# Key projections moved from a decoder's cross attention into its scan, and the side products of cross attention placed anew

**Trace summary.** The page is one execution under the profiler, slowest core; times in us unless marked ns, Lnnn a source line. Parts: engine busy times, 40 slices in busy tenths (PEclk is TensorE's granted clock), DMA queues, the critical chain, the costliest instruction groups (busy, mean ns, idle before and its releaser), DMA issues. The chain is left out here.

```text
span 2672.6 us, 49570 instructions
## 1 busy us (share of the span) xinstructions
PE 2288.4 (86%) x19682; PEld 1560.1 (58%) x19682; DVE 1747.9 (65%) x3198; ACT 1393.4 (52%) x2450; POOL 1151.9 (43%) x612
## 2 busy tenths in 40 slices
PE   5788878879876789999996899999978888788899
PEld 2455545546455434545453688999845455577557
DVE  2899999999999666887867431111336667466523
ACT  4677677667765266676756321111246666233331
POOL 2899999999999434343433102222220000200030
PEclk8988989889987799999998899999989999899999
DMA  5031130230331254344435324555220000200030
GB/s 219 2 134 64 71 135 35 93 142 2 126 119 56 72 141 93 77 97 81 93 73 120 111 92 172 185 187 178 91 76 1 1 1 1 93 11 2 1 112 32
DMA packets 125830, 226.79 MB, mean 85 GB/s; under 512 B 7617, under 2 KB 97217, under 8 KB 109473
## 3 DMA queue, kind: packets, MB, share of 16 engines
q1 hardware_dynamic: 121856, 213.39, 25.6%
q0 software_dynamic: 3744, 10.23, 1.1%
HBM read 201.18 MB, written 22.41 MB: 84 GB/s over the span
## 5 line engine op out<-in xcount | busy, mean ns | idle before, releaser
L213 POOL TENSOR_TENSOR m_h<-m_h,m_bc 128x1024 f32<-128x1024 f32 x256 | 608.6, 2397 | 47.1 <-DVE m_h L558 47.0
L558 DVE TENSOR_TENSOR_SCAN m_h<-m_da,m_h 128x1024 f32<-128x1024 f32 x256 | 577.2, 2273 | 10.5 <-ACT m_da L431 10.1
L431 ACT ACTIVATE m_da<-x_rows,m_a_neg 128x511 f32<-128x511 f32 x512 | 331.5, 681 | 154.8 <-DVE m_h L558 148.9
L977 POOL TENSOR_SCALAR c_pr<-c_pr,c_share 128x512 f32<-128x512 f32 x128 | 200.0, 1563 | 367.6 <-DVE c_share L1259 367.6
L290 PEld LDWEIGHTS m_psy<-m_ident,m_h 128*128 128x128 f32 x2048 | 269.5, 158 | 144.3 <-POOL m_h L213 72.7
L290 PE MATMUL m_psy<-m_ident,m_h 128*128 128x128 f32 x2048 | 307.2, 303 | 49.9 <-POOL m_h L213 49.6
L545 DVE TENSOR_TENSOR m_h<-m_dtx,m_bc 128x1024 f32<-128x1024 f32 x192 | 230.8, 1202 | 9.4 <-PE m_psy L290 5.3
L232 PE MATMUL m_rot<-early_ctx,early_w 128*128 128x512 f32 x240 | 144.4, 733 | 87.1 <-ACT m_gz L407 62.3
L1142 ACT ACTIVATE c_pr<-c_pr,c_low 128x512 f32<-128x512 f32 x256 | 180.9, 707 | 2.9 <-DVE c_low L1251 2.7
L1148 ACT ACTIVATE c_pr<-c_pr,c_share 128x512 f32<-128x512 f32 x128 | 92.4, 722 | 167.3 <-DVE c_share L1259 166.9
L1023 PE MATMUL c_psS<-c_kT,c_qT 64*128 64x512 f32 x512 | 151.2, 668 | 30.3 <-DVE c_low L1251 26.2
(11 more groups left out here) (400 smaller groups left out, 4055.4 us busy)
## 6 DMA issues: line engine op xcount, KB each, us to landing
m_bc<-bc_dram SPq DMA_DIRECT2D x32, 2048.0 KB, 8.8
e_up<-in_up SPq DMA_DIRECT2D x39, 1024.0 KB, 4.9
c_vr<-v_dram SPq DMA_DIRECT2D x128, 256.0 KB, 5.0
v_dram<-c_stage SPq DMA_DIRECT2D x32, 256.0 KB, 2.1
e_down<-in_down SPq DMA_DIRECT2D x8, 1024.0 KB, 11.5
e_down<-y_dram SPq DMA_DIRECT2D x8, 512.0 KB, 7.5
h_w<-in_w SPq DMA_DIRECT2D x2, 2048.0 KB, 13.7
early_w<-in_in_w SPq DMA_DIRECT2D x2, 1024.0 KB, 8.2
```

What stands on the lines that cost most here:

```text
L213: pool.tensor_tensor(hq, hq, bc[:, 1, NP * s:NP * (s + 1), :], ALU.mult).then_inc(p_ready, 1)
L431: ins = act.activation(da[:, n % 2, e, at:at + L - 1], dt[:, u, j, at:at + L - 1], ACT.Exp, scale=a_neg[:, u, j, NP * s + e:NP * s + e + 1])
L558: dve.tensor_tensor_scan(flat, decay, flat, 0.0, ALU.mult, ALU.add).then_inc(scanned, 1)
L977: pool.tensor_scalar(s, s, share[:, n % 3, 0:1], None, ALU.mult).then_inc(p_scaled[0], 1)
```

**Timings so far.**

| | us |
|---|---|
| median of 3 runs (2673.07 to 2675.93) | 2675.8 |
| profiled execution, its time | 2674.35 |
| profiled execution, its span | 2672.6 |
| TensorE matmul busy | 2288.4 (86%) |
| VectorE busy | 1747.9 (65%) |
| ScalarE busy | 1393.4 (52%) |
| GpSimd busy | 1151.9 (43%) |

**Reference program.**

```python
# scan (forward and backward direction summed), per batch
xi, z = split(x @ in_proj_w.T)                  # 512 inner features each
xc = silu(conv(xi, conv_w) + conv_b)            # four taps
dt, Bm, Cm = split(xc @ x_proj_w.T)
dt = softplus(dt @ dt_proj_w.T + dt_proj_b)
h[t] = exp(dt[t] * A) * h[t-1] + dt[t] * xc[t] * Bm[t]      # 16 states per feature
yo = ((sum over states of h * Cm) + xc * D) * silu(z) @ out_proj_w.T
# cross attention; the context does not depend on the scan
k, v = ctx @ w_k, ctx @ w_v                     # 16 heads x 64
q = x_normed @ w_q
o = softmax(q @ k.T / 8, masked) @ v
x = x_normed + layer_norm(o @ w_o + b_o + ctx)
```

**Change tried.** All 32 key projections (8 per batch) leave the cross attention stage. Each unit of the scan makes four of them, in slots 18, 23, 28 and 30 (18, 20, 22, 24 in the last unit), through the bank `rot`; ScalarE copies each to a staging tile four slots later, it is stored to memory, and cross attention loads it. To make room, the scan's input weights, taps and output weights are held for one direction at a time and loaded again for each unit. In cross attention, the query projections, output projections and most value projections now stand in even units; some value projections and the transposes of x stand in odd ones. Head outputs are kept in a ring of ten in place of eight, and VectorE's normalisation steps move to later units.

```diff
-        in_w = nxt.w
+        in_w = nxt.w[:, 0]
+        wk = nxt.w[:, 1]
         xp_w = sb("xp_w", [P, 2, NJ, DBL])
         dt_w = sb("dt_w", [DBL, DI])
-        out_w = sb("out_w", [P, 2, NJ, D])
+        out_w = sb("out_w", [P, NJ, D])
         ident = sb("ident", [P, P])
-        taps = sb("taps", [P, 2, NJ, 4, P])
+        taps = sb("taps", [P, NJ, 4, P])
+        k_ctx = sb("k_ctx", [P, KD, L])
+        k_out = sb("k_out", [P, 2, L])
...
+            number("k", 4 * i)
+            if i + 1 < NU:
                 for j in range(NJ):
                     number("dt", i + 1, j)
+            number("k", 4 * i + 1)
+            if i + 1 < NU:
                 for m in range(NJ):
                     number("in", i + 1, NJ + m)
+            for m in range(2, 4):
+                number("k", 4 * i + m)
         for g in range(2):
             number("out", NU - 1, g)
+
+        def key_slots(i):
+            return (18, 23, 28, 30) if i + 1 < NU else (18, 20, 22, 24)
...
+                def load_in(i, half):
+                    if i >= 1:
+                        if i == 1 and half == 0:
+                            sp.wait_ge(first_full, NJ)
+                        else:
+                            sp.wait_ge(rot_full, numbers["in", i - 1, NJ * half + NJ - 1] + 1)
+                    cols = slice(DI * half, DI * (half + 1))
+                    sp.dma_start(in_w[:, :, cols], d["in_w"][:, i % 2, :, cols]).then_inc(in_loaded[half], 16)
+
+                def load_taps(i):
+                    if i == 1:
+                        sp.wait_ge(first_full, 2 * NJ)
+                    elif i >= 2:
+                        sp.wait_ge(rot_full, numbers["conv", i - 1, NJ - 1] + 1)
+                    sp.dma_start(taps[:], d["taps"][:, i % 2]).then_inc(taps_loaded, 16)
+
+                def load_out(i):
+                    if i >= 1:
+                        sp.wait_ge(rot_full, numbers["out", i - 1, 1] + 1)
+                    sp.dma_start(out_w[:], d["out_w"][:, i % 2]).then_inc(out_loaded, 16)
+
+                def load_k_ctx(b):
+                    if b >= 1:
+                        sp.wait_ge(rot_full, numbers["k", NM * b - 1] + 1)
+                    sp.dma_start(k_ctx[:], d["ctxT"][:, :, b * L:(b + 1) * L]).then_inc(k_ctx_loaded, 16)
+
+                def store_k(n):
+                    sp.wait_ge(k_kept, n + 1)
+                    sp.dma_start(k_dram[n // NM, n % NM], k_out[:, n % 2]).then_inc(k_stored[n % 2], 16)
...
+                    if i >= 2:
+                        store_k(4 * (i - 2) + 2)
+                        store_k(4 * (i - 2) + 3)
+                    if i >= 3 and i % 2 == 1:
+                        load_k_ctx((i - 1) // 2)
+                    if i >= 1 and i + 1 < NU:
+                        load_in(i + 1, 0)
+                        load_taps(i + 1)
+                    if i >= 2:
+                        load_out(i - 1)
...
+                    if i >= 1:
+                        store_k(4 * (i - 1))
                     load_bc(i, 0)
+                    if i >= 1:
+                        store_k(4 * (i - 1) + 1)
...
+                def k_proj(n):
+                    b, m = divmod(n, NM)
+                    pe.wait_ge(wk_loaded, 16)
+                    pe.wait_ge(k_ctx_loaded, 16 * (b + 1))
+                    pe.wait_ge(rot_free, numbers["k", n])
+                    for k in range(KD):
+                        mm = pe.matmul(rot[:], wk[:, k, m * P:(m + 1) * P], k_ctx[:, k, :], start=(k == 0), stop=(k == KD - 1))
+                    mm.then_inc(rot_full, 1)
...
+                        if q in key_slots(i):
+                            k_proj(4 * i + key_slots(i).index(q))
...
+                def keep_k(n):
+                    act.wait_ge(rot_full, numbers["k", n] + 1)
+                    if n >= 2:
+                        act.wait_ge(k_stored[n % 2], 16 * (n // 2))
+                    act.copy(k_out[:, n % 2], rot[:]).then_inc(rot_free, 1)
+                    act.wait_ge(rot_free, numbers["k", n] + 1)
+                    act.nop().then_inc(k_kept, 1)
...
+                        if i >= 1 and q in (0, 2):
+                            keep_k(4 * (i - 1) + 2 + q // 2)
+                        if q >= 4 and q - 4 in key_slots(i):
+                            keep_k(4 * i + key_slots(i).index(q - 4))
...
+    NO = NM + 2
...
-        FIRST = [("k", 0)] + [("v", m) for m in range(4)] + [("k", 7)] + [("v", m) for m in range(4, NM)] + [("q", 0), ("q", 7)]
-        NKV = NM + 2
-        LATE = {2 * m - 2 + s: (what, m) for m in range(1, 6) for s, what in enumerate("kq")}
-        LATE.update({12: ("k", 6), 13: ("q", 6)})
-        AHEAD = {14: ("k", 0), 15: ("k", 1), 18: ("q", 0), 19: ("q", 1)}
-        AHEAD.update({4 * m + 8 + s: (what, m) for m in range(2, 6) for s, what in enumerate("kq")})
-        AHEAD.update({22: ("v", 0), 23: ("v", 1), 26: ("v", 2), 27: ("v", 3)})
-        BEFORE = {10: 0, 11: 1}
-        AFTER = {30: 0, 31: 1}
-        BEHIND = {0: ("k", 6), 1: ("q", 6), 2: ("k", 7), 3: ("q", 7), 8: ("v", 4), 9: ("v", 5), 12: ("v", 6), 13: ("v", 7)}
-        OUT = {4: 0, 5: 1, 6: 2, 7: 3}
+        FIRST = [("v", m) for m in range(NM)] + [("q", 0), ("q", 7)]
+        NV = NM
+        LATE = {2 * m - 2: ("q", m) for m in range(1, 7)}
+        AHEAD = {2 * m + 16: ("q", m) for m in range(6)}
+        AHEAD.update({14: ("v", 0), 27: ("v", 1), 28: ("v", 2), 30: ("v", 3)})
+        BEFORE = {13: 0, 15: 1}
+        AFTER = {29: 0, 31: 1}
+        BEHIND = {0: ("q", 6), 2: ("q", 7), 1: ("v", 4), 5: ("v", 5), 9: ("v", 6), 12: ("v", 7)}
+        OUT = {4: 0, 6: 1, 8: 2, 10: 3}
...
+                for m in range(NM):
+                    sp.dma_start(kT[:, m, :], k_dram[0, m]).then_inc(k_loaded[m], 16)
...
+                def load_k(b, m):
+                    sp.wait_ge(s_full, UNITS * (b - 1) + LT * (m + 1))
+                    sp.dma_start(kT[:, m, :], k_dram[b, m]).then_inc(k_loaded[m], 16)
...
-                            mm = pe.matmul(psX[:, 0:D], oT[:, m, t * P:(t + 1) * P], wo[:, m, :],
+                            mm = pe.matmul(psX[:, 0:D], oT[:, (NM * (b - 1) + m) % NO, t * P:(t + 1) * P], wo[:, m, :],
...
+                    if u % LT == 0:
+                        pe.wait_ge(k_loaded[u // LT], 16 * (b + 1))
...
-                    if p >= NM and p % NM == 0:
-
-                        act.wait_ge(x_full, numbers[p // NM * UNITS + 7] + 1)
-                    act.copy(oT[:, p % NM, :].rearrange("p (t a q) -> p a t q", a=NQ, q=SQ),
+                    if p >= NO and p % NM == 2:
+
+                        act.wait_ge(x_full, numbers[p // NM * UNITS + 10] + 1)
+                    act.copy(oT[:, p % NO, :].rearrange("p (t a q) -> p a t q", a=NQ, q=SQ),
...
-                before_parts = {0: yo_stats, 2: yo_apply, 3: yo_scale, 4: yo_shift, 5: yo_add, 6: x_stats, 9: x_apply}
-                behind_parts = {19: next_stats, 23: next_apply}
-                norm_parts = {8: statistics, 11: normalise, 13: scale, 15: shift, 17: add_to_x}
+                before_parts = {0: yo_stats, 2: yo_apply, 3: yo_scale, 5: yo_shift, 7: yo_add, 9: x_stats, 11: x_apply}
+                behind_parts = {22: next_stats, 25: next_apply}
+                norm_parts = {12: statistics, 14: normalise, 16: scale, 18: shift, 20: add_to_x}
```

More of the change, by code:

```diff
@@ L67, in mamba_stage @@
         rot = ps("rot", [P, L])
-        w_loaded = [sem(f"w_loaded{n}") for n in range(3)]
+        w_loaded = sem("w_loaded")
+        in_loaded = [sem(f"in_loaded{n}") for n in range(2)]
+        taps_loaded = sem("taps_loaded")
+        out_loaded = sem("out_loaded")
+        wk_loaded = sem("wk_loaded")
+        k_ctx_loaded = sem("k_ctx_loaded")
+        k_kept = sem("k_kept")
+        k_stored = [sem(f"k_stored{n}") for n in range(2)]
         x_loaded = sem("x_loaded")
@@ L137, in _ @@
+                def load_k_ctx(b):
[5 more added lines that the diff above has]
+                    sp.dma_start(k_dram[n // NM, n % NM], k_out[:, n % 2]).then_inc(k_stored[n % 2], 16)
+                load_in(0, 0)
                 sp.dma_start(xT[:], d["xT"][:, :, 0:L]).then_inc(x_loaded, 16)
-                for dst, name in ((taps, "taps"), (small, "small"), (ident, "ident"), (xp_w, "xp_w"),
-                                  (a_neg, "a_log")):
-                    sp.dma_start(dst[:], d[name]).then_inc(w_loaded[1], 16)
+                load_taps(0)
@@ L146, in store_bc, with load_x @@
+                load_in(0, 1)
+                load_in(1, 0)
+                load_taps(1)
+                def load_x(b):
+                    sp.wait_ge(rot_full, numbers["in", 2 * b - 1, 2 * NJ - 1] + 1)
+                    sp.dma_start(xT[:], d["xT"][:, :, b * L:(b + 1) * L]).then_inc(x_loaded, 16)
                 def store_bc(i):
@@ L165, in _ @@
                     store_bc(i)
+                    if i >= 1:
+                        store_k(4 * (i - 1))
                     load_bc(i, 0)
+                    if i >= 1:
```

(75 more changed lines are left out.)

51 lines of the change are left out of this document (25 added, 26 removed).

**Outcome.** Faster: a run takes 1.1% less time than it did.

The kernel took 2648.57 us (median of 4 runs, 2642.42 to 2650.24) against 2675.86 us before: 27.3 us less, ratio 0.9893 with a 95% interval of 0.9874 to 0.9913. The profiled execution's span went from 2672.6 to 2646.7 us.

What follows compares the result with a forecast made beforehand. TensorE was taken to set the pace in cross attention and VectorE to limit the scan. Gaining 50 us, less 8 charged in the scan, plus 2 given back, made 44 us: 2632 us forecast, range 2614 to 2654.

Steps and rivals of the forecast that it cites:

- 32 of 1.98, 63 us: Cross attention: taking out 32 projections of 1.98 us each removes 63 us of TensorE time on the path.
- The pair of units: Cross attention: with one side product in a pair of units, the pair falls from 7.98 to about 6.0 us.
- The scan: Scan: VectorE stays the limit at 98% busy; bank turnover and 32 more ScalarE copies are charged 8 us.
- TensorE's load: Scan: the added work raises TensorE by 63 to 80 us in about 870, from 85% to 92 to 94% busy.
- The strongest counter-case: Scan: bank turnover costs 7 us per unit, 56 over eight against 52 gained; kernel 2680 us; chance of slower 0.04.
- The start: Kernel start: waiting for only half the input weights and taps gives back a few us, 2 in the sum.
- The gain in cross attention: Cross attention: of the 63 us of TensorE time taken out, 50 us are taken as gained.
- VectorE would become the limit: Cross attention: VectorE, 80% busy, binds batches with few side products left and units with a normalisation step.

**Why the prediction was right, and which term was too large.**

The forecast was 2632 us with a range of 2614 to 2654; measured was 2648.6 (ratio 0.9893 [0.9874, 0.9913]), inside the range and near its upper end. The gain was forecast as 44 us and came as 27. Two errors partly cancelled: cross attention gained 17 us less than forecast, and the scan cost less than charged.

**Main cause of the outcome.** TensorE set the pace of the cross attention loop (busy 485.75 of 541.6 us before), and 30 key projections left it; each had moved the next scores by 1.91 us, together 57 us (the prediction counted 32 of 1.98, 63 us, but two stood ahead of the loop). The loop became 33.3 us shorter (541.6 to 508.3), and the scan stage, its start and the way to the loop 6.4 us longer (3.1 of it by chance, as told below). The new places matter at least as much as the removal: with the side products and VectorE's normalisation steps put back to their old units and the keys still projected in the scan, the loop took 525.4 us (17.1 more than changed) and the whole kernel 2670.97 us (22.4 more; 0.9985 [0.9973, 0.9997] of the time before). An odd unit with scores, the values' product and a projection kept TensorE for 5 us as before, and the emptied even unit waited for VectorE.

**The pair of units: right.** Two units that lose one projection were to fall from 7.98 to about 6.0 us; where nothing disturbs them, they take 6.15.

**The scan: right in kind, cheaper than charged.** 8 us were charged for the work put there. The stage grew by 2.3 us (843.5 to 846.2 us in five profiles with the keys in the scan, 840.4 to 841.2 in four without), and VectorE waited for TensorE's sums 0.9 us in 500 us, as little as before (1.2). TensorE's load was misjudged: it was to be 92 to 94% busy and was 86% (172.39 of 200 us, 169.09 before). Over the scan its busy time grew by 26 us (667.5 to 693.4) and not by 63 to 80, as its granted clock rose at the same time, from 0.88 and 0.85 in the two halves of the scan to 0.91 and 0.90. The strongest counter-case, a loss of 7 us in each scan unit through the shared bank, did not occur.

**The start: nothing gained, and 3.1 us of chance.** Half the weights to wait for was to give back 2 us; in the profiled executions the first scan started 3.1 us later. The first matmuls started at 8.34 us (8.17 before): in both kernels the wait that ends last is for x and not for the weights, so smaller weights brought nothing. The 3.1 us came of TensorE's speed: the first projections and the time-step projections took 10.17 and 5.35 us in place of 8.87 and 3.70. From 11.8 to 14.4 us it started 3 matmuls in place of 6 (1.03 to 1.06 us each until 14.47 us, where the kernel before had 0.59 from 11.72 us on), and the granted clock, 0.50 from 38.4 us on (from 39.0 before), caught the time-step projections, which had ended at 38.7 us before. That is no effect of the change: the changed kernel with its bulk loads in cross attention cut took 8.70 and 3.69 us for them, and the kernel before with the same cut 10.17 and 5.36.

**The gain in cross attention: mis-sized.** The step that failed is "I take 50 us as gained" in cross attention; it measured 33.3. The prediction gave only one reason for loss, that VectorE would become the limit. Its waits did grow (TensorE stood before its scores 38.5 us for VectorE, 26.2 before), but VectorE's share stayed at 81% of the loop (410.76 of 508.3), so it was never the limit on average, and cutting its normalisation steps to a quarter left the distance between the kernels as it was (30.1 us). Two more terms were missing. TensorE stood 17.2 us, in place of 3.5, where no instruction held it. And its granted clock in batches 1 and 2 fell from 1.00 to 0.97 and 0.96: what its instructions took above their usual time rose from about 14.7 to 23.3 us in the loop, and the time with 0.50 granted from 41.0 to 58.0 us. So the 24 us between 57 and 33 are two halves: TensorE stood 12.8 us longer (68.7 for 55.9), and its busy time fell by 46.1 us only.

These losses hide each other. In the changed kernel, cutting VectorE's normalisation steps to a quarter shortened the loop by 11.3 us, cutting the bulk loads (value gathers to a sixteenth, key loads to 32 of 512 columns) by 6.0, and both together by 35.0 (to 473.3 us). In the kernel before, both cuts gave 21.2 (to 520.4). So with both cut the change is worth 47.1 us of its 57 and not 33.3: 14 us of the 24 that were missing are held by VectorE's steps and the bulk loads together. These are loops of one execution each; the medians of the whole kernels give the same 14 us (distance 41.1 with both cuts, 27.3 uncut). The remaining 10 are seen in the timelines as instructions that took longer (about 15.1 us against 6.2), with 0.50 granted for 34.1 us against 17.1, but were not isolated by a run.

Most of the time for which no instruction held TensorE is, by the counts told above, a wait for its own instructions. Of the 17.2 us, 5.5 stand before three output projections, one of which starts right behind ScalarE's copy of the last head output; the rest is mainly five stops of 11.1 us together. In all nine profiles, of both kernels and their cut forms, there are 27 such stops of more than 0.5 us in the loop, and each ends 1.2 to 1.7 us after a packet of 16,384 bytes of the instruction queue q8 has landed, each time at 449 instructions more than 256 for each packet before it; the longest, 5.8 us, cut a product after 93 of its 128 matmuls. With the bulk loads cut the five stops became two (5.5 us), and with VectorE's steps cut as well two of 2.8 us in place of nine of 25.9. So the loads bring half of this time in the one case and most of it in the other; why two stops stay, and where the packet is held up, is open. The kernel before has nearly as many of these packets (65 with 1.06 MB from 950 to 1455 us, the changed one 68 with 1.11 MB), and one stop of 3.2 us where the changed one has five of 11.1.

**What to carry to other kernels.**

Work taken off the engine that set the pace came home here only as far as the units left over were balanced: look at the order of the work in each unit, not at the share of busy time, and move what remains into the short units (here, with VectorE's steps moved along, worth 17 of the loop's 33 us and 22 of the kernel's 27). When the pace setter speeds up, price the small waits that had slack before: here the side steps of the next engine (waits for VectorE 38.5 us in place of 26.2), the data and instruction traffic (five stops of 11.1 us in place of one of 3.2), and the granted clock (0.50 for 58.0 us of the loop in place of 41.0). Cut two suspected waits together before ruling either out, since each can hide behind the other (here 11.3 and 6.0 us singly, 35.0 together). And before reading a few us of one profile as an effect, look at the same stage in runs that leave it alone: here the start moved by 3 us with either kernel.

**What the hardware showed that was not expected.**

- TensorE's granted clock fell to 0.50 behind some of its waits. It stood 1.08 us and then 2.10 us around a pair of scores (1262.8 to 1267.1 us), and the projection that followed took 3.68 in place of 1.98 us, with 0.50 granted from 1267.2 to 1270.6 us; the granted clock of 1263 to 1271 us was 0.79, and of 1311 to 1325 us, around a wait of 3.30 us, 0.76. In the kernel before, the same two stretches and all of batches 1 and 2 ran at 1.00. It did not fall behind each wait of this length: around those of 2.04 us before 1087.89 us and of 2.24 us before 1221.11 us the changed kernel kept 1.00.
- Four scalings on VectorE that take 1.76 to 1.86 us at other times took 3.59 us (from 1310.86 us on) while GpSimd ran its 2.35 us addition. The kernel before has the same meeting (3.74 us at 1186.27 us), and either has three in the loop (3.59 to 3.94 us), so it costs both.
